# First attention: scores in row groups of 32 and products split around the fifth transpose; second attention: another order of jobs

## The chip, the cores and the metric

The kernel runs on one core of a Trainium2 chip. The metric is the time of one execution on the device in microseconds (us). One more execution was taken by the hardware profiler; all rows below come from it.

## The reference

Two layers work on 64 sequences of 128 tokens with 128 features, and a context of 77 tokens for each sequence. Each layer is a cross attention with 16 heads and a mixture of experts, each behind a layer norm and added to its input:

```python
x = x + _L0_xattn_ref(_layernorm(x), ctx_1024, ctx_1024, ...)      # heads of 8 features
x = x + _L0_ffn_ref(_layernorm(x), ...)                            # 8 experts, all summed, one gate
x = x + _L1_xattn_ref(_layernorm(x), ctx_1024, ctx_1024, mask, ...)  # heads of 64 features
x = x + _L1_ffn_ref(_layernorm(x), ...)                            # 8 experts, the two best of each token
# an attention, in short:
qh, kh, vh = heads(q @ Wq), heads(k @ Wk), heads(v @ Wv)
attn = softmax(einsum('bnhc,bmhc->bhnm', qh, kh) * scale)          # 128 x 77 scores per head
out = einsum('bhnm,bmhc->bnhc', attn, vh).reshape(B, N, -1) @ Wo + bo
```

## The kernel before, in words

Four stages follow one another: `first_attention`, `dense_experts`, `fused_attention` (the second attention) and `routed_experts`. Each engine runs a list of instructions written out by hand, in order; semaphores join them. A product that wants full precision is made of three matmuls (`passes`, lines 58 to 62): high by high, high by low, low by high part.

**First attention.** Sequences go in 16 groups of four. A unit is one sequence and eight of its heads, so there are 128 units, two per sequence; unit n has group n // 8, sequence n // 2 % 4 in it, and u = n % 2 says which heads. The loops over n on PE, ACT, DVE and POOL run over steps; step n of PE (lines 665 to 675) holds, in this order: the first four `transposes` of unit n - 1 into the bank PT, the `scores` of unit n + 1, the five `values` products of unit n - 2, the `last_transpose` of unit n - 1 (into PT again), and the `fronts` of the step: what the next group needs (context, keys, values, queries), and what the last one leaves (output product, new norm, gate logits). Fronts are set by number of step in lines 114 to 133; steps with n % 8 = 7 have none.

For the scores, queries lie turned, features on partitions: 64 partitions (8 heads of 8) per unit. The keys `kbd` are block-diagonal: on the 64 rows of a unit there are 8 x 77 columns, and only a head's own 8 rows hold its keys, the rest is zero (cleared once by `clear`, line 315). `spread_keys` (line 244) writes them with 16 DMAs per group. `scores` (line 622) takes two halves of four heads (308 columns), one bank each, three matmuls on 64 rows for each.

DVE takes maxima and subtracts them (`softmax`, line 472), ACT takes the exponential (line 364), and `turned` (line 369) copies PT out twice: after the first four transposes (line 373) and after the fifth (line 375). ACT's order in a step is: exponential of unit n, both copies of unit n - 1, copies of the step's fronts. `transposes` waits until the copy of the fifth is done (line 639), `last_transpose` until the copy of the first four is done (line 645), `values` until both are done for its own unit, a step earlier.

**Second attention.** Here a unit is one sequence and eight heads too, but four units of one half (eight heads of a group of four sequences) follow each other: half = n // 4. The keys and values of half h + 1 are made while half h runs. A job ("k", half, h) makes one head's keys for four sequences, copied by ACT (high part, line 1043) and DVE (low part, line 1156). A job ("v", half, t, q) makes values of four heads for rows t of the stacked context; ACT alone copies it out (line 1050). The jobs' results go through four banks by turns (R, with `ring_done`). `jobs_of` (line 716) says which jobs stand in which of the four steps i; for half h, i = 0 is the step that makes the first scores of half h - 1, and i = 3 the last step before the first scores of half h, which wait for all eight keys (line 1452). PE's step (lines 1503 to 1516): scores of n + 1 (two mask matmuls, six others), four transposes of n - 1, two jobs, fifth transpose, the other jobs, values of n - 1. ACT's step: copy of the four transposes, copy of the first job, exponential of n + 1, copy of the fifth transpose, copies of the other jobs. DVE's step (lines 1344 to 1369): residual of n - 2, statistics where due, softmax of n + 1, low part of the first job, sums, low parts of the other jobs, what is due of norm and routing. POOL divides by the sums (`weigh`), and sends tokens.

SP carries the values through DRAM (`flatten`, line 907): it waits until both jobs of a t are copied out, stores them, waits until they have landed (line 916), and loads them as the value products need them, before it goes on. `inputs` (line 897) loads the mask and the context of a group on the same queue.

The routing of the second mixture is prepared here: ("rt", g) turns the new norm of group g, ("lg", g) makes its logits, `route_a` to `route_e` choose experts and slots for a chunk of two or four groups, and POOL sends the chunk's rows, two (or three) per step, each an indirect DMA. What is not sent by the last step is sent behind the loop (line 1000), ahead of the root for the last group (line 1002).

## Time and profile before

| | us |
|---|---|
| median of three runs | 2283.46 (2281.19 to 2284.2) |
| the profiled execution | 2290.36 |
| its span, first to last instruction | 2288.6 |
| PE busy | 1984.9 (87%) |
| PE's weight loader busy | 1651.7 (72%) |
| DVE (VectorE) busy | 1631.4 (71%) |
| ACT (ScalarE) busy | 1059.8 (46%) |
| POOL busy | 719.4 (31%) |

Engines: PE is the matmul engine, PEld its loader of stationary operands, which works ahead of PE; SPq is the queue from which DMAs are issued. An L_ name is a tile of the running attention, L62 is line 62 of the kernel. A row of a timeline gives start, duration, engine, line and operation; in brackets stands the idle time of the engine before it and what ended it ("issue" means nothing that the profile shows). A matmul's duration has its way through the array in it, so the distance between starts is what counts. Waits are given as us in total, times, and the longest.

### The profile page before, as it was taken

How to read it: one execution, taken by the hardware profiler on the slowest of the kernel's cores; microseconds unless marked ns; L12 is line 12 of the kernel's file. 1: busy time of each engine (PE TensorE's matmuls, PEld its weight loads, DVE VectorE, ACT ScalarE, POOL GpSimd, SP SyncE). 2: the span in 40 equal slices, each digit the busy share in tenths (PEclk: the TensorE clock that was granted, in tenths of full speed). 3: DMA queues.
4: the chain of work that ended last, by engine and by line, in shares of the span. 5: the costliest groups of instructions: out<-in, count | busy, mean ns of one | idle time of the engine just before them, and what ended most of it. 6: DMA issues, size and time to landing. Idle time of an engine off the chain costs nothing. (4 is left out here: it accounts for less than half of the span.)

```text
span 2288.6 us, 36173 instructions
## 1 busy us (share of the span) xinstructions
PE 1984.9 (87%) x11726; PEld 1651.7 (72%) x11726; DVE 1631.4 (71%) x3467; ACT 1059.8 (46%) x2067; POOL 719.4 (31%) x711
## 2 busy tenths in 40 slices
PE   5999999995898999967999899899998179999991
PEld 4888888884666777756888788788877157777770
DVE  4667777773887777745888888888888247777775
ACT  2444544442444444424555455455554046556550
POOL 3222222221332000001223364264265514444441
PEclk9989999997999999978999999999999589999995
DMA  2111111120994000023444354344444156666656
GB/s 45 29 28 29 32 32 32 31 53 2 393 398 168 0 0 0 0 46 102 123 125 123 111 143 124 113 134 135 119 130 114 33 174 213 218 200 208 210 187 220
DMA packets 349320, 261.83 MB, mean 114 GB/s; under 512 B 89494, under 2 KB 308890, under 8 KB 343969
## 3 DMA queue, kind: packets, MB, share of 16 engines
q1 hardware_dynamic: 322768, 206.87, 31.5%
q10 hardware_dynamic: 17296, 35.94, 4.1%
q0 software_dynamic: 9088, 16.94, 2.3%
q8 instruction: 87, 1.43, 0.3%
q14 instruction: 81, 0.66, 0.1%
HBM read 141.78 MB, written 111.83 MB: 111 GB/s over the span
## 5 line engine op out<-in xcount | busy, mean ns | idle before, releaser
L1993 ACT ACTIVATE E_G<-E_U,B 128x512 f32<-128x512 f32 x256 | 176.5, 689 | 232.0 <-PE E_U L62 230.1
L952 POOL TENSOR_TENSOR L_Pm<-L_Pm,L_inv 128x616 f32<-128x616 f32 x128 | 155.7, 1217 | 312.6 <-DVE L_inv L1176 311.9
L1674 POOL DMA_INDIRECT slots_out<-E_YS,E_XI x156 | 167.5, 1074 | 255.9 <-DVE E_YS L1707 218.0
L60 PE MATMUL E_Y<-E_GP,E_W 128*128 128x512 f32 x412 | 177.4, 431 | 47.0 <-DVE E_GP L1963 36.1
L1692 DVE SCALAR_TENSOR_TENSOR E_G<-E_U,E_BI,E_SL 128x512 f32<-128x512 f32 x156 | 117.1, 751 | 114.7 <-ACT E_SL L1742 92.9
L1963 DVE TENSOR_TENSOR E_GP<-E_G,E_GP 128x512 fp32r<-128x512 f32 x256 | 191.8, 749 | 8.8
L1062 ACT COPY L_PTs<-L_PT 128x512 f32<-128x512 f32 x128 | 75.2, 587 | 264.1 <-PE L_PT L1469 262.4
L1490 PE MATMUL L_Y<-L_VF,L_PTs 128*128 128x128 f32 (+1 forms) x1280 | 175.1, 280 | 20.2 <-ACT L_PTs L1067 20.1
L1490 PEld LDWEIGHTS L_Y<-L_VF,L_PTs 128*128 128x128 f32 (+1 forms) x1280 | 161.1, 192 | 37.7 <-ACT L_PTs L1067 25.9
L658 PE MATMUL L_O<-L_VB,L_PTs 128*128 128x72 f32 (+1 forms) x1280 | 177.5, 286 | 0.4 <-ACT L_PTs L375 0.4
L658 PEld LDWEIGHTS L_O<-L_VB,L_PTs 128*128 128x128 f32 (+1 forms) x1280 | 158.5, 197 | 23.8 <-issue 23.8
L1742 ACT ACTIVATE E_SL<-E_U,E_BI 128x512 f32<-128x512 f32 x156 | 107.5, 689 | 142.3 <-PE E_U L62 77.3
L62 PE MATMUL E_Y<-E_GP,E_W 128*128 128x512 f32 x412 | 165.1, 401 | 0.0
L61 PE MATMUL E_Y<-E_GP,E_W 128*128 128x512 f32 x412 | 164.6, 400 | 0.0
L60 PEld LDWEIGHTS E_Y<-E_GP,E_W 128*128 128x128 f32 x412 | 78.3, 190 | 113.7 <-DVE E_GP L1963 52.7
L1961 DVE CAST E_GP<-E_G 128x512 fp32r<-128x512 f32 x256 | 119.4, 466 | 55.2 <-ACT E_G L1993 54.4
L476 DVE TENSOR_REDUCE L_top<-L_S 128x8 f32<-128x616 f32 x128 | 102.2, 798 | 65.7 <-PE L_S L62 65.7
L977 POOL DMA_INDIRECT slots_in<-L_shared,L_POS x128 | 126.5, 988 | 44.0 <-issue 32.0
L1163 DVE TENSOR_REDUCE L_top<-L_S 128x8 f32<-128x616 f32 x128 | 101.8, 795 | 52.9 <-PE L_S L62 52.7
L60 PE MATMUL E_U<-E_XT,E_W 128*128 128x512 f32 x312 | 130.8, 419 | 3.1 <-DMA E_W<-weight_parts 2.8
L1056 ACT ACTIVATE L_Pm<-L_Pm 128x616 f32<-128x616 f32 x128 | 91.9, 718 | 83.9 <-DVE L_Pm L1167 83.9
L375 ACT COPY L_PTs<-L_PT 104x128 f32<-104x128 f32 x128 | 34.1, 266 | 199.9 <-PE L_PT L646 199.9
(253 smaller groups left out, 5772.7 us busy)
## 6 DMA issues: line engine op xcount, KB each, us to landing
E_W<-weight_parts SPq DMA_DIRECT2D x39, 1024.0 KB, 6.0
slots_in<-E_blank ACTq DMA_DIRECT2D x1, 35100.0 KB, 139.2
L_VF<-values_flat SPq DMA_DIRECT2D x128, 256.0 KB
E_W<-weight_parts SPq DMA_DIRECT2D x39, 512.0 KB, 6.9
values_flat<-L_VR SPq DMA_DIRECT2D x64, 308.0 KB
E_XI<-slots_in SPq DMA_DIRECT2D x39, 260.0 KB, 2.8
E_YI<-slots_out SPq DMA_DIRECT2D x16, 512.0 KB, 6.6
L_VF<-values_flat SPq DMA_DIRECT2D x128, 52.0 KB
```

The source lines that it names most:

```text
L60: nc.tensor.matmul(out, left[0], right[0], start=start, stop=False)
L61: nc.tensor.matmul(out, left[0], right[1], start=False, stop=False)
L62: return nc.tensor.matmul(out, left[1], right[0], start=False, stop=stop)
L658: last = pe.matmul(O[:, u * HH * VW:(u + 1) * HH * VW], PTs[0:rows, n % 2, c, :], VB[0:rows, g % 2, j, c, :, u, :], start=c == 0, stop=c = ...
L952: nc.gpsimd.tensor_tensor(p, p, inv[:, n % PB].unsqueeze(2).to_broadcast([P, HH, KL]), ALU.mult).then_inc(p_done, 1)
L977: nc.gpsimd.indirect_dma_start(prep.XS, bass.IndirectOffsetOnAxis(ap=POS[:, k, g0 * GB + b:g0 * GB + b + 1], axis=0), XN[:, c % 2, b, k, : ...
L1490: last = pe.matmul(Y[:, j * P:(j + 1) * P], PTs[0:rows, n % 2, c, :], VF[0:rows, n % FB, c, :], start=False, stop=s == 1 and c == CH - 1, ...
L1674: nc.gpsimd.indirect_dma_start(prep.YD, bass.IndirectOffsetOnAxis(ap=XI[:, i % XB, j, P:P + 1].bitcast(U32), axis=0), YS[i % 2][:, j, :], ...
L1692: nc.vector.scalar_tensor_tensor(G[:, n % 2, :], U[:, n % 2, 1, :], BI[:, i % XB, NC + c:NC + c + 1], SL[:, n % 2, :], ALU.add, ALU.mult). ...
L1961: nc.vector.tensor_copy(GP[0][:, c % 4, :], G[:, c % 4, :]).then_inc(h_done, 1)
L1963: nc.vector.tensor_tensor(GP[1][:, c % 4, :], G[:, c % 4, :], GP[0][:, c % 4, :].bitcast(F32), ALU.subtract).then_inc(l_done, 1)
L1993: nc.scalar.activation(G[:, c % 4, :], U[:, c % 4, :], ACT.Gelu, bias=dense.B1[:, c:c + 1]).then_inc(g_done, 1)
```

## The change

In the first attention `kbd` gets half the columns: on 32 rows (four heads) stand 4 x 77 columns, and the other half of a unit's heads uses the same columns on the next 32 rows. `scores` makes the same six matmuls of 308 columns on 32 rows, by turns for the two halves, each half with its own row group and its own bank. `values` is cut in two: chunks 0 and 1 stand ahead of `last_transpose`, chunks 2 to 4 behind it. In the second attention the jobs of a half are put in another order: keys end one step earlier, and the last step makes values only. The norm's turning and the logits for routing, the routing of a chunk and its sending start two steps later. SP asks for the inputs of a group five steps earlier, and flattens values in steps 0, 2 and 3 of a half.

```diff
@@ -161,7 +161,7 @@
         three = sb("three", [P, P], BF16)
         cx = sb("cx", [KL, GB, P])
         kst = sb("kst", [P, 2, KW], F32R)
-        kbd = [sb(f"kbd{i}", [P, 2, GB, HW], F32R) for i in range(2)]
+        kbd = [sb(f"kbd{i}", [P, 2, GB, 4 * KL], F32R) for i in range(2)]
         VS = sb("VS", [KL, GB, HH, 2, VW])
         VB = sb("VB", [P, 2, GB, CH, HH, 2, VW])
         Pm = sb("Pm", [P, PB, HW])
@@ -249,7 +249,7 @@
                         sp.wait_ge(cleared[g], 3 - g)
                     for head in range(NH):
                         rows = slice(DH * head, DH * head + DH)
-                        sp.dma_start(kbd[g % 2][rows, :, :, head % HH * KL:(head % HH + 1) * KL].bitcast(F32),
+                        sp.dma_start(kbd[g % 2][rows, :, :, head % 4 * KL:(head % 4 + 1) * KL].bitcast(F32),
                                      kst[rows].rearrange("p t (b k) -> p t b k", k=KL).bitcast(F32)
                                      ).then_inc(kbd_loaded[g % 2], 16)
 
@@ -626,11 +626,12 @@
                         pe.wait_ge(kbd_loaded[g % 2], 16 * NH * (g // 2 + 1))
                     if n >= 2:
                         pe.wait_ge(sub_done, n - 1)
-                    rows = slice(64 * u, 64 * u + 64)
-                    x = [x[rows, (g * GB + j) * P:(g * GB + j + 1) * P] for x in XT]
-                    for q in range(2):
-                        last = passes(nc, S[:, n % 2, q, 0:4 * KL], x,
-                                      [kbd[g % 2][rows, i, j, 4 * KL * q:4 * KL * (q + 1)] for i in range(2)])
+                    at = (g * GB + j) * P
+                    for i, (x, k) in enumerate(((0, 0), (0, 1), (1, 0))):
+                        for q in range(2):
+                            rows = slice(64 * u + 32 * q, 64 * u + 32 * q + 32)
+                            last = pe.matmul(S[:, u, q, 0:4 * KL], XT[x][rows, at:at + P], kbd[g % 2][rows, k, j, :],
+                                             start=i == 0, stop=i == 2)
                     last.then_inc(s_full, 1)
 
                 def transposes(n):
@@ -646,18 +647,19 @@
                     pe.transpose(PT[0:LASTROWS, 0:P], Pm[:, n % PB, (CH - 1) * P:HW], const.ident[:]
                                  ).then_inc(pt_full, 1)
 
-                def values(n):
+                def values(n, chunks):
                     g, j, u = n // 8, n // 2 % GB, n % 2
                     if n % 8 == 0:
                         pe.wait_ge(vb_loaded[g % 2], 16 * len(PIECES) * (g // 2 + 1))
                     if n >= 2:
                         pe.wait_ge(norm_done, n // 2)
                     pe.wait_ge(pt_done, 2 * n + 2)
-                    for c in range(CH):
+                    for c in chunks:
                         rows = P if c < CH - 1 else LASTROWS
                         last = pe.matmul(O[:, u * HH * VW:(u + 1) * HH * VW], PTs[0:rows, n % 2, c, :],
                                          VB[0:rows, g % 2, j, c, :, u, :], start=c == 0, stop=c == CH - 1)
-                    last.then_inc(val_done, 1)
+                    if CH - 1 in chunks:
+                        last.then_inc(val_done, 1)
 
                 for key in fronts[-1]:
                     front(key)
@@ -668,9 +670,11 @@
                     if n + 1 < NU:
                         scores(n + 1)
                     if 2 <= n <= NU + 1:
-                        values(n - 2)
+                        values(n - 2, (0, 1))
                     if 1 <= n <= NU:
                         last_transpose(n - 1)
+                    if 2 <= n <= NU + 1:
+                        values(n - 2, (2, 3, 4))
                     for key in fronts.get(n, ()):
                         front(key)
 
@@ -715,9 +719,13 @@
 
     def jobs_of(half, i):
 
-        if i == 3:
-            return [("k", half, 6), ("k", half, 7)]
-        return [("k", half, 2 * i), ("v", half, i, 0), ("k", half, 2 * i + 1), ("v", half, i, 1)]
+        if i == 0:
+            return [("k", half, 0), ("v", half, 0, 0), ("k", half, 1), ("v", half, 0, 1)]
+        if i == 1:
+            return [("k", half, 2), ("v", half, 1, 0), ("k", half, 3), ("k", half, 4)]
+        if i == 2:
+            return [("k", half, 5), ("v", half, 1, 1), ("k", half, 6), ("k", half, 7)]
+        return [("v", half, 2, 0), ("v", half, 2, 1)]
 
     TROWS = [P, P, GB * KL - 2 * P]
     PIECES = [[(0, 77, 0, 0), (77, 51, 1, 0)], [(0, 26, 1, 51), (26, 77, 2, 0), (103, 25, 3, 0)], [(0, 52, 3, 25)]]
@@ -735,10 +743,10 @@
     routing = {}
     sending = {}
     for g in range(NG - 1):
-        schedule(8 * g + 12, ("rt", g))
-        schedule(8 * g + 13, ("lg", g))
+        schedule(8 * g + 14, ("rt", g))
+        schedule(8 * g + 15, ("lg", g))
     for c, (g0, groups) in enumerate(CHUNKS[:-1]):
-        at = 8 * (g0 + groups) + 6
+        at = 8 * (g0 + groups) + 8
         for i, part in enumerate("abc"):
             routing[at + i] = (part, c)
         schedule(at + 3, ("cnt", c))
@@ -927,12 +935,13 @@
                 for t in range(3):
                     flatten(0, t)
                 flatten(1, 0)
+                inputs(1)
                 for n in range(NU):
-                    if n % 8 == 0 and n // 8 + 1 < NG:
-                        inputs(n // 8 + 1)
-                    half, t = (n + 1) // 4 + 1, (n + 1) % 4
-                    if half < 2 * NG and t < 3:
-                        flatten(half, t)
+                    if n % 8 == 3 and n // 8 + 2 < NG:
+                        inputs(n // 8 + 2)
+                    half, i = (n + 1) // 4 + 1, (n + 1) % 4
+                    if half < 2 * NG and i != 1:
+                        flatten(half, max(i - 1, 0))
 
             @block.gpsimd
             def _(pool):
```

## Rows read from the trace of the kernel before

**Rows 1.** Stretches: length; busy (count) of PE, PEld, DVE, ACT, POOL; clock; DMA; GB/s.
```profile
33.00:529.00 496.00, 479.60 (x3471) 418.27 (x3470) 345.82 (x791) 234.34 (x483) 129.14 (x148) 0.99 0.18 32
...
1046.00:1775.00 729.00, 663.60 (x4593) 583.87 (x4592) 603.51 (x1377) 373.84 (x859) 311.47 (x303) 0.99 0.44 124
...
1775.00:1830.00 55.00, 9.11 (x58) 7.69 (x56) 14.40 (x59) 3.37 (x8) 29.10 (x32) 0.59 0.11 34
```

**Rows 2.** Waits in the first attention: who waited for whom, us, times, longest.
```profile
PEld L_PT L641 <- issue: 26.5, 79, 0.7
...
PEld L_S L60 <- issue: 22.0, 125, 0.3
```

**Rows 3.** Timeline of the weight loader in one step of the first attention.
```profile
286.92 0.42 PEld L641 LDWEIGHTS L_PT<-ident,L_Pm 128*128 128x128 f32 x4
...
287.50 0.18 PEld L60 LDWEIGHTS L_S<-L_kbd,XT 64*128 64x128 f32 x1 [0.17 <-issue]
...
287.61 0.19 PEld L61 LDWEIGHTS L_S<-L_kbd,XT 64*128 64x128 f32 x1
...
287.75 0.18 PEld L62 LDWEIGHTS L_S<-L_kbd,XT 64*128 64x128 f32 x1
...
288.17 0.18 PEld L62 LDWEIGHTS L_S<-L_kbd,XT 64*128 64x128 f32 x1
...
288.55 1.19 PEld L658 LDWEIGHTS L_O<-L_VB,L_PTs 128*128 128x128 f32 x10 [0.19 <-issue]
...
289.61 0.18 PEld L646 LDWEIGHTS L_PT<-ident,L_Pm 128*104 128x104 f32 x1
...
290.41 0.31 PEld L641 LDWEIGHTS L_PT<-ident,L_Pm 128*128 128x128 f32 x3 [0.62 <-issue]
```

**Rows 4.** Timeline, first attention: ScalarE in that step and behind a front.
```profile
290.03 0.27 ACT L375 COPY L_PTs<-L_PT 104x128 f32<-104x128 f32 x1 [1.78 <-PE L_PT L646]
...
313.15 0.48 PEld L641 LDWEIGHTS L_PT<-ident,L_Pm 128*128 128x128 f32 x4 [0.16 <-issue]
...
313.47 0.59 ACT L362 CAST XT<-L_R 128x512 fp32r<-128x512 f32 x1 [0.44 <-PE L_R L62]
...
313.95 0.72 ACT L367 ACTIVATE L_Pm<-L_Pm 128x616 f32<-128x616 f32 x1
...
314.57 0.58 ACT L373 COPY L_PTs<-L_PT 128x512 f32<-128x512 f32 x1
```

**Rows 5.** Waits in the second attention, PE and its weight loader.
```profile
PEld L_S L1459 <- issue: 29.9, 31, 1.2
...
PE L_S L1459 <- DVE L_K L1156: 21.6, 25, 1.0
...
PEld L_Y L1490 <- ACT L_PTs L1067: 25.4, 29, 2.6
...
PEld L_R L1419 <- DVE L_K L1156: 9.3, 12, 1.5
```

**Rows 6.** Waits of the SP queue over the whole span.
```profile
SPq L922 <- DMA values_flat<-L_VR: 430.6, 96, 7.6
...
SPq L912 <- ACT L_VR L1050: 41.6, 15, 7.3
```

**Rows 7.** Timeline at the end of a half in the second attention.
```profile
1223.96 0.30 PEld L1490 LDWEIGHTS L_Y<-L_VF,L_PTs 104*128 104x128 f32 x2 [0.42 <-ACT L_PTs L1067]
...
1224.74 0.43 DVE L1156 TENSOR_TENSOR L_K<-L_R,L_K 128x308 fp32r<-128x308 f32 x1
...
1225.39 0.10 PEld L1459 LDWEIGHTS L_S<-L_mb,ident_bf 128*128 128x128 bf16 x1 [1.13 <-issue]
```

**Rows 8.** Timeline behind the last unit of the second attention.
```profile
1788.47 0.96 POOL L977 DMA_INDIRECT slots_in<-L_shared,L_POS  x1 [0.30 <-issue]
...
1789.74 0.95 POOL L977 DMA_INDIRECT slots_in<-L_shared,L_POS  x1 [0.30 <-issue]
...
1791.80 1.11 DVE L1211 TENSOR_SCALAR L_shared<-X,MV,L_rstd 128x128 f32<-128x128 f32 x4 [8.97 <-POOL L_rstd L957]
```

## The prediction

> **What bounds the kernel now.** The table of busy time by stretch comes first: the change touches the first attention (496 us) and the second (729 us, with its routing tail of 55 us) [rows 1]. In both PE is busy over 90% of the stretch and the granted clock is 0.99 of full speed, that is the 2.4 GHz level, so PE's own order is what to read; VectorE has 345.82 of 496 us in the first, but 603.51 of 729 us in the second [rows 1].
>
> Next the waits of the first attention. PE's weight loader stood still 26.5 us before the four transposes of a unit (79 times) and 22.0 us before the scores (125 times) [rows 2]. The timeline of one step (one unit's turn in PE's loop) shows why [rows 3]: transposes at 286.92, scores from 287.50, the ten weight loads of the five value products from 288.55, the fifth transpose at 289.61, the next transposes at 290.41, 0.62 us of them idle. In between stands ScalarE's copy of the fifth transpose, 290.03 to 290.30 [rows 4]; the transposes write the same bank and start 0.11 us after it. So a step without other PE work ("front") behind the fifth transpose waits 0.62 us for a copy that PE itself released late; a short front hides part of it.
>
> In the second attention the list of waits names the late work: 29.9 us (31 times) before the mask matmuls that open the scores, 21.6 us of it at PE put down to VectorE's low part of the keys; 9.3 us before the routing transposes; 25.4 us before the last value chunk, for ScalarE's copy [rows 5]. The timeline of the last step of a half shows two of these: the last chunk waits 0.42 us, and the low part of key 7 runs 1224.74 to 1225.17 while PE stands still 1.13 us until 1225.39 [rows 7]. The SP queue must be read too: it spends 430.6 us waiting for its own stores of the values (96 times, 4.5 us each), and waits for ScalarE's value copies only 41.6 us [rows 6]. The rest of its time is one serial chain, so the second attention can shrink by about 42 us before that queue sets the pace.
>
> **First attention, the split of the products.** It removes no instruction. The fifth transpose moves in front of three products, six loads at (289.61 - 288.55)/10 = 0.106 us [rows 3], 0.64 us earlier; its copy needs 289.61 to 290.30 plus 0.11 = 0.80 us [rows 3, 4], and the remaining products and its own load now cover 0.64 + 0.11 = 0.75 us of that. So nearly all of the 26.5 us before the transposes goes [rows 2]: 25 us. The price: the fifth transpose now waits sooner for the copy of the first four. In a step behind a front that ScalarE must copy, that copy ends at 314.57 + 0.58 = 315.15, 2.00 us after the step's start at 313.15 [rows 4]; PE arrives after 0.65 (transposes, drain) + 1.05 (scores) + 0.43 (two products) = 2.13 us, so as things stand the wait is just covered. Behind it in PE's queue are three products and the fronts; nobody else needs them sooner. If that cover is gone, each 0.1 us earlier is worth nothing there.
>
> **First attention, the scores.** Six matmuls of 308 columns stay, on 32 rows instead of 64, alternating between two row groups and two banks. No row shows 32-row matmuls, so bounds. Now first score load to first product load is 288.55 - 287.50 = 1.05 us, loads 0.11 us apart, then 0.14 us, paced by the matmuls [rows 3]. Upper end: loads and matmuls of the two groups overlap fully, three pairs at 0.14 us: the last load's matmul starts at 0.11 + 0.28 instead of 0.78, 0.39 us saved. Middle: matmuls overlap but weights still go in one after another at 0.106 us, the pace of the products: four intervals from 0.14 to 0.11, 0.12 us saved. Lower end: no overlap, nothing saved; below that lies the slower rival. I take the middle, because 0.106 us is the fastest load pace of any row here. It counts in the five of eight steps where the copy is not the limit: 0.12 x 5 x 16 groups = 9.6 us, less some for VectorE, whose softmax then ends after the step's end in the two steps with short fronts: 7 us. Full overlap gives about 15 us, since the copy at 2.00 us then binds nearly everywhere. By the Trainium skill, TensorE: Matmul & The Clock Gate, Part 3, matmuls on distinct row groups start some 4 ns apart (four tiles gained 3.07 times); by that rule the upper end would hold, and no row here tests it.
>
> Clearing half the block-diagonal keys costs nothing either way: POOL is busy 129.14 of 496 us [rows 1]. The 16 spreading DMAs per group keep their bytes and place on the SP queue. First attention: 25 + 7 = **32 us** less, bounds 22 and 41.
>
> **Second attention, the order of jobs.** Per half the same eight key and six value jobs. Keys end one step earlier, and the last step holds two value jobs, which ScalarE alone copies out. So the scores of the next half find all keys: 29.9 us go [rows 5]. The routing transposes move two steps on, into that light step, away from banks held by key parts, and their input has been ready for three steps: 9.3 us go. There they also stand between the fifth transpose and the products, which covers the 0.42 us [rows 7] in some 15 of the 29 waits of its row [rows 5]: 6 us; the longer ones of that row, up to 2.6 us, belong to the routing computation, and stay. Gross 45 us. Against it: in two of four steps VectorE now has three key parts of 0.43 us [rows 7] and in one none; it is busy 83% of the stretch, so in the steps that also hold statistics its softmax comes up to 1 us later, and the exponential stands ahead of the last copy in ScalarE's queue. And SP allows 42 us [rows 6]. I take 36 us, with 15 and 42 as ends. The input loads (two DMAs) are issued five steps earlier on the SP queue, past value stores that wait behind them 0.9 us at most per group; the value stores have several steps until their use, and nothing waits for them sooner.
>
> **The tail pays.** Routing and sending start two steps later, and two sends belong to a step, so four sends that ran before the last steps now come after the loop, ahead of POOL's last root. Sends follow each other at 1789.74 - 1788.47 = 1.27 us; VectorE has already stood still 8.97 us for that root [rows 8]. Nothing hides them: 4 x 1.27 = **5 us** more. Second attention net: 36 - 5 = **31 us**.
>
> **The sum.** 32 + 31 = 63 us. The profiled execution took 2290.36 us (span 2288.6), so 2227 us there; it lies 6.9 us above the median 2283.46, and from the median the forecast is **2220 us**.
>
> **The rivals.** (1) Full overlap of the row groups: first attention 40, total 71, 2212 us. For it: separate banks and row groups; against it: no load pace under 0.106 us [rows 3]. (2) No overlap: first attention 25, total 56, 2227 us. (3) VectorE takes the place of the late keys: where its softmax slips, the last copy and so the products slip; 0.35 us in each of four heavy steps of 15 groups takes 21 us back, total 42, 2241 us. For it speaks 83% busy, against it that its other waits for PE in the light steps give room. (4) Slower: each change of row group inside a unit's scores drains the array as the change between 64 and 128 rows does, 0.17 us in front of the scores and 0.19 us behind them [rows 3]. Five more changes cost 5 x 0.17 = 0.85 us per unit and nothing hides them, since PE then binds in every step: 0.85 x 128 = 109 us, less the split's 25 us and the second attention's 31 us: 2283.5 + 53 = 2336 us. It decides from 56/(5 x 128) = 0.09 us per change on. Against it: a unit's two banks are already written one after the other without such a gap, and loads there follow at 0.14 us [rows 3]; but no row changes group within a unit. By the Trainium skill, TensorEngine Tiling (Array Packing), Key Properties, a change of tiling mode drains and a change of tile alone does not: the 0.17 us agree with the first half, and the second half would rule this rival out.
>
> **How the numbers follow.** Forecast 47%, full overlap 15%, no overlap 15%, VectorE 15%, drains 8%, of which 2% so small that the gain is just eaten. The range takes full overlap together with the 42 us that SP allows (2283.5 - 41 - 42 + 5 = 2205) and no overlap together with VectorE (2283.5 - 25 - 10 = 2249), widened a little upwards for the lower end of 15 us: 2204 to 2254. Only the drains lie outside. Faster by over 0.2% (4.6 us, about what a measurement of this kernel can tell from no change): 0.92; within 0.2%: 0.02; slower: 0.06.
>
> **What the profile of the changed kernel will show.** The first attention's stretch is some 32 us shorter, PE idle before the transposes nearly gone, and in its place a small idle before the fifth transpose put down to the copy of the first four. From the first score load to the first product load about 0.93 us: 0.66 means full overlap, 1.05 none, over 1.5 drains. In the second attention no idle before the mask matmuls put down to VectorE's keys; SP's wait for ScalarE down from 41.6 us to a few. At the end VectorE's wait for POOL's root grows from 8.97 to about 14 us. The forecast is wrong if VectorE's softmax starts late in the steps with three keys and PE waits for the last copy in each of them, or if the score interval grows.

## The result, and the profile after

The changed kernel takes **0.9856 times** the time before (95% interval 0.9812 to 0.9899), which is 2250.6 us beside 2283.46: faster, but by 33 us where 63 were forecast (2220), and only just inside the range of 2204 to 2254. One thing has to be known to read this number: the ratio rests on the three of its seventeen executions that lost least clock (2238.1, 2248.1 and 2271.3 us), and in the median of sixteen timed executions the changed kernel is the slower one, 2310.4 us (2238.1 to 2418.7) against 2285.1 (2281.2 to 2322.7). The long times go with a low granted clock: 0.922 over the whole execution at 2238.1 us, 0.835 at 2418.7, 0.947 in the profiled execution before.

The profile shown here is one of the long executions: 2394.72 us, span 2392.9. That makes it the right one to look at, because it shows where the time goes. Lines have moved: transposes are now L642, the fifth one L647, scores L633, products L659, and everything in the second attention stands 9 lines further down.

The slices of the span come first (the page's second part; PEclk in tenths of full speed):

```profile
PE   5999999999959889999589999999999449999991
PEclk9855555555679999999699999999999669999996
```

PE is busy throughout slices 2 to 11, and its clock is at half of the full rate in slices 3 to 10. That is the first attention. The stretches that answer to [rows 1], in the same columns:

```profile
33.00:673.00 640.00, 634.38 (x3465) 552.97 (x3467) 347.42 (x788) 232.66 (x482) 129.35 (x148) 0.61 0.14 25
1188.00:1872.00 684.00, 652.01 (x4571) 582.29 (x4569) 579.68 (x1372) 376.90 (x859) 306.71 (x299) 0.98 0.47 132
1872.00:1935.00 63.00, 12.67 (x84) 11.22 (x82) 16.87 (x62) 4.45 (x10) 33.73 (x36) 0.58 0.11 34
```

The second attention is shorter, as forecast, at the clock it had. The first has the same work in 640 us instead of 496, at 0.61 instead of 0.99. Finer stretches of it show two levels and a cycle:

```profile
62.00:105.00 43.00, 42.30 (x360) 36.10 (x360) 32.97 (x71) 23.47 (x50) 8.32 (x10) 1.00 0.19 36
105.00:146.00 41.00, 41.00 (x200) 35.66 (x199) 20.53 (x47) 14.44 (x30) 8.32 (x10) 0.50 0.13 23
146.00:149.00 3.00, 3.00 (x30) 2.82 (x27) 1.76 (x3) 0.61 (x2) 0.00 (x0) 1.00 0.18 27
149.50:190.00 40.50, 40.50 (x196) 35.16 (x195) 20.54 (x47) 14.04 (x29) 8.32 (x10) 0.50 0.12 21
190.50:193.50 3.00, 3.00 (x29) 2.81 (x26) 1.76 (x3) 0.51 (x2) 0.00 (x0) 1.00 0.18 28
```

The clock's records begin with a rise at 60.6 us. Before it the rows count the clock as full, but the steps are as slow as at the lower level (steps 4 and 5 take 5.23 and 5.55 us, as they do there later). From 60.6 to 105 us PE runs at the 2.4 GHz level. Then the clock falls to the 1.2 GHz level, rises for some 3 us about 41 us later and falls again. This goes on for eleven such rises, until the fronts thin out at 627 us. PE did not stand still for it: it is busy all the time in the low rows, and the longest idle of its loader in the ten us ahead of the first fall is 0.23 us. A group of eight steps takes 44.40 us in this state, against 30.67 before.

Adding up both traces by stage (first starts of a line's instructions; us):

| stage | before | after | difference |
|---|---|---|---|
| first attention, first to last score load | 502.3 | 646.9 | +144.6 |
| from there to the second attention's first scores (experts) | 519.8 | 517.8 | -2.0 |
| second attention, 125 steps | 719.5 | 673.6 | -45.9 |
| last steps, last routing and sends | 73.3 | 81.6 | +8.3 |
| second experts | 447.5 | 446.9 | -0.6 |
| sum | | | +104.4 |

The sum is the difference of the spans (2392.9 - 2288.6 = 104.3). So the second attention did what it should, and the first lost more than the whole change had to give, in this execution. How much the first would have gained at its full clock only the experiments can tell.

At the full clock the loader's timeline of one step reads (answers to [rows 3]):

```profile
97.14 0.44 PEld L633 LDWEIGHTS L_S<-L_kbd,XT 32*128 32x128 f32 x6 [0.17 <-issue]
97.76 0.52 PEld L659 LDWEIGHTS L_O<-L_VB,L_PTs 128*128 128x128 f32 x4 [0.18 <-issue]
98.37 0.13 PEld L647 LDWEIGHTS L_PT<-ident,L_Pm 128*104 128x104 f32 x1
98.44 0.74 PEld L659 LDWEIGHTS L_O<-L_VB,L_PTs 128*128 128x128 f32 x6
...
102.35 0.13 PEld L647 LDWEIGHTS L_PT<-ident,L_Pm 128*104 128x104 f32 x1 [0.23 <-ACT L_PTs L373]
```

From the first score load to the first product load it is 97.76 - 97.14 = 0.62 us, where it was 1.05 and the forecast said 0.93: the row groups overlap fully. The idle of 0.17 and 0.18 us in front of the scores and behind them is what it was, and there is none between the groups. The last row, of the next step, shows the small new idle before the fifth transpose that the forecast named.

In the second attention the waits (columns as in [rows 5]) that answer to those:

```profile
PEld L_Y L1499 <- ACT L_PTs L1076: 21.4, 18, 2.6
...
PEld L_S L1468 <- issue: 0.5, 3, 0.2
```

The late keys are gone (29.9 to 0.5 us), and the routing transposes, now L1428, stand in the list no more (9.3 us before). SP's wait for ScalarE's copies, 41.6 us in [rows 6], is 0.9 us at one place; its chain of value stores is somewhat longer than before (430.6):

```profile
SPq L930 <- DMA values_flat<-L_VR: 448.2, 96, 8.2
```

And the tail (answers to [rows 8]):

```profile
1894.75 0.96 POOL L986 DMA_INDIRECT slots_in<-L_shared,L_POS  x1 [0.30 <-issue]
1895.74 1.05 POOL L966 TENSOR_TENSOR L_rstd<-L_ve,minus_half 128x4 f32<-128x4 f32 x1
1896.82 0.86 DVE L1220 TENSOR_SCALAR L_shared<-X,MV,L_rstd 128x128 f32<-128x128 f32 x3 [13.77 <-POOL L_rstd L966]
```

VectorE waits 13.77 us for POOL's root, 8.97 before; about 14 was forecast.

### The profile page after: what moved, and what is told of

It is laid out like the page before. It is cut to its first block and busy times, and to the rows that moved or that the text cites. A ratio compares the mean times of both kernels' runs of the same rounds, so it can differ in the third digit from the quotient of the medians.

```text
span 2392.9 us, 36298 instructions
## 1 busy us (share of the span) xinstructions
PE 2129.1 (89%) x11726; PEld 1785.8 (75%) x11726; DVE 1613.3 (67%) x3467; ACT 1062.6 (44%) x2067; POOL 714.2 (30%) x711
## 5 line engine op out<-in xcount | busy, mean ns | idle before, releaser
L659 PEld LDWEIGHTS L_O<-L_VB,L_PTs 128*128 128x128 f32 (+1 forms) x1280 | 256.3, 287 | 35.1 <-issue 33.2
L659 PE MATMUL L_O<-L_VB,L_PTs 128*128 128x72 f32 (+1 forms) x1280 | 280.3, 373 | 0.5 <-DVE L_On L468 0.2
L476 DVE TENSOR_REDUCE L_top<-L_S 128x8 f32<-128x616 f32 x128 | 102.0, 797 | 75.6 <-PE L_S L633 75.0
L986 POOL DMA_INDIRECT slots_in<-L_shared,L_POS x128 | 126.6, 989 | 44.4 <-issue 32.4
L633 PE MATMUL L_S<-L_kbd,XT 32*128 32x308 f32 x768 | 130.5, 466 | 7.2 <-DMA L_kbd<-L_kst 7.2
L458 DVE TENSOR_TENSOR XT<-L_R,XT 128x512 fp32r<-128x512 f32 (+1 forms) x80 | 51.9, 648 | 122.2 <-ACT XT L362 100.4
L1182 DVE TENSOR_REDUCE L_den<-L_Pm 128x8 f32<-128x616 f32 x128 | 101.7, 795 | 39.6 <-ACT L_Pm L1065 39.5
```

Of the source, the lines that this page charges most:

```text
L633: last = pe.matmul(S[:, u, q, 0:4 * KL], XT[x][rows, at:at + P], kbd[g % 2][rows, k, j, :], start=i == 0, stop=i == 2)
L659: last = pe.matmul(O[:, u * HH * VW:(u + 1) * HH * VW], PTs[0:rows, n % 2, c, :], VB[0:rows, g % 2, j, c, :, u, :], start=c == 0, stop=c = ...
L986: nc.gpsimd.indirect_dma_start(prep.XS, bass.IndirectOffsetOnAxis(ap=POS[:, k, g0 * GB + b:g0 * GB + b + 1], axis=0), XN[:, c % 2, b, k, : ...
```

## The experiments

**Which part loses the clock?** The first four kernels take the change apart. Theory A put the low clock down to the 32-row scores; rival B to dense packing as such; rival C to the chip.

**1. The change with the scores of before.**

```diff
-                    for i, (x, k) in enumerate(((0, 0), (0, 1), (1, 0))):
-                        for q in range(2):
-                            rows = slice(64 * u + 32 * q, 64 * u + 32 * q + 32)
...
+                    rows = slice(64 * u, 64 * u + 64)
+                    for q in range(2):
+                        last = passes(nc, S[:, n % 2, q, 0:4 * KL], x, ...)
```

> The change with its scores put back to the form of before (six matmuls on 64 rows, one bank after the other, and the wide key tile); the split of the products and the new job order stay. Theory A (the 32-row scores are what lets TensorE's granted clock fall to the 1.2 GHz level, 0.54 in the first attention of the changed kernel's profile): granted clock of the first attention back at 0.95 or more, and the time is that of before less the split's 25 us and the 37.5 us that the second attention lost in the changed kernel's trace (743.6 to 706.1 us from its first scores to VectorE's last wait): 2283 - 62 = 2221 us. Rival B (any order that packs TensorE more densely lets the clock fall): clock below 0.8 in the first attention and 2240 to 2420 us. Rival C (a disturbance of the chip, not of the kernel): clock and spread as for the kernel before that runs beside it.

Measured: median 2219.1 us (2206.5 to 2268.0, four executions), ratio 0.9668 [0.9592, 0.9744]. The sum of split and job order holds. But its trace is no clean picture: its first rise to the 2.4 GHz level came only at 144.6 us, the clock was low again from 148.0 to 161.6 us, and it fell twice later, for 6.8 us each, right behind a step n%8 = 3.

**2. Row groups alone.**

```diff
-                        last = passes(nc, S[:, n % 2, q, 0:4 * KL], x, ...)
+                            last = pe.matmul(S[:, u, q, 0:4 * KL], XT[x][rows, at:at + P], kbd[g % 2][rows, k, j, :],
+                                             start=i == 0, stop=i == 2)
```

> The kernel before with only the scores changed to row groups of 32 and two banks by turns (products whole, old job order). Theory A: the clock falls to the 1.2 GHz level for long stretches of the first attention; every us at that level costs about 0.4 us (a group of eight steps takes 44.4 us there against 25.6 us ahead of the fall), so that the time is the 2240 to 2420 us of the changed kernel plus about 62: 2300 to 2480 us, widely spread. Rival B: clock as before, and the 0.43 us shorter score interval shows: 128 x 0.25 = 32 us less, 2251 us. Rival C: as before, within the spread of the kernel beside it.

Measured: 2225.1 us (2218.5 to 2239.8), ratio 0.9703 [0.9657, 0.9749]. Theory A falls: with 32-row scores and nothing else the clock stays up from 61.5 to 460.9 us, where it falls behind the gate products of step 123 (n%8 = 3), and the gain is nearly eight times the 7 us that the forecast gave this part beside the split. Eight steps take 27.30 us, against 30.67.

**3. The split alone.**

```diff
-                        values(n - 2)
+                        values(n - 2, (0, 1))
                     if 1 <= n <= NU:
                         last_transpose(n - 1)
+                    if 2 <= n <= NU + 1:
+                        values(n - 2, (2, 3, 4))
```

> The kernel before with only the fifth transpose moved between the value products. Prediction's step: the 26.5 us idle before the transposes go, 25 us less: 2258 us, clock as before (theory A). Rival B: the denser order alone lets the clock fall, below 0.9 over the first attention, and the time is 2260 to 2400 us.

Measured: 2264.0 us (2255.7 to 2281.3), ratio 0.9887 [0.9811, 0.9963]. Eight steps take 29.04 us. The group of the four transposes in the first attention (count; busy, mean; idle before, releasers):

```profile
L641 PEld LDWEIGHTS L_PT<-ident,L_Pm 128*128 128x128 f32 x488 | 59.3, 149 | 2.4 <-issue 0.4
```

The idle of 26.5 us [rows 2] is gone, and the clock stays up from 86.1 to 471.8 us, where it falls for 10.3 us. Rival B falls with it.

**4. The job order alone**, that is everything of the change in the second attention, of which the core is:

```diff
-        if i == 3:
-            return [("k", half, 6), ("k", half, 7)]
-        return [("k", half, 2 * i), ("v", half, i, 0), ("k", half, 2 * i + 1), ("v", half, i, 1)]
+        if i == 0:
+            return [("k", half, 0), ("v", half, 0, 0), ("k", half, 1), ("v", half, 0, 1)]
...
+        return [("v", half, 2, 0), ("v", half, 2, 1)]
```

> The kernel before with only the second attention's job order changed (with its routing and sending two steps later and the input loads moved). The first attention is untouched, so its clock is 0.99 by every theory. From the changed kernel's trace 37.5 us less: 2246 us; by the prediction's own sum 31 us less: 2252 us. If VectorE's three-key steps took the gain back, 2273 us.

Measured: 2250.1 us (2245.6 to 2253.4), ratio 0.9815 [0.9771, 0.9859]. Its 125 steps take 673.9 us, its tail 81.5, as in the changed kernel. Its times scatter by 8 us. Rival C is answered by the kernel before: it never went above 2322.7 us in the sixteen executions that belong to the result.

So each part gains alone, and neither of the first attention's two parts costs the clock alone. **5. Row groups and job order without the split** asks whether the two together do (theory D):

```diff
-                        values(n - 2, (0, 1))
+                        values(n - 2)
                     if 1 <= n <= NU:
                         last_transpose(n - 1)
-                    if 2 <= n <= NU + 1:
-                        values(n - 2, (2, 3, 4))
```

> The change without the split of the products: row groups in the scores and the new job order. The runs before this one: row groups alone took a group of eight steps from 30.67 to 27.30 us (54 us over the stage), job order alone 37 us. Theory D (the low clock of the changed kernel needs split and row groups together): both gains add, 2283 - 54 - 37 = 2192 us, granted clock of the first attention 0.95 or more. Rival A (32-row scores with the new order are enough): clock below 0.8 there, 2240 us or more.

Measured: 2192.8 us (2182.6 to 2212.6), ratio 0.9604 [0.951, 0.9699]. Both gains add, as theory D has it. This is the change without its split, and by the ratios it is 58 us faster than the change. Its trace holds the full clock from 94 us to the end of the first attention, at 27.3 us for eight steps.

The split even costs something beside the row groups. The changed kernel ran only one group of eight steps with all its fronts at the full clock, steps 12 to 19. The first transposes of this group and of the next, and below them the same of steps 20 and 28 of kernel 5:

```profile
76.97 0.47 PEld L642 LDWEIGHTS L_PT<-ident,L_Pm 128*128 128x128 f32 x4
104.84 0.69 PEld L642 LDWEIGHTS L_PT<-ident,L_Pm 128*128 128x128 f32 x4
...
120.36 0.47 PEld L642 LDWEIGHTS L_PT<-ident,L_Pm 128*128 128x128 f32 x4
147.66 0.47 PEld L642 LDWEIGHTS L_PT<-ident,L_Pm 128*128 128x128 f32 x4
```

That is 27.87 us with the split and 27.30 without.

**What drops the clock in the changed kernel?** In every trace so far in which it fell inside the loop, it fell between the last 1.5 us of a step n%8 = 3 and 1.8 us into the next. Step 3 carries the twelve gate products (L_GW, a weight load of 128 x 128 for 8 columns each) and four transposes; step 4 begins with four more. Theory W: this stretch, with its loads for few columns and its transposes, makes the clock fall. Rival P: the length of the group of eight steps decides. Rival B as above.

**6. Two more matmuls per unit**, and **7. two more transposes per unit**, ahead of the scores:

```diff
+                    for q in range(2):
+                        pe.matmul(S[:, u, q, 0:4 * KL], XT[0][:, at:at + P], kbd[g % 2][:, 0, j, :], start=True, stop=True)
```

```diff
+                    for q in range(2):
+                        pe.transpose(S[:, u, q, 0:P], XT[0][:, at:at + P].bitcast(F32), const.ident[:])
```

> The changed kernel with two more matmuls ahead of each unit's scores (128 rows, 308 columns, into the same banks; the scores overwrite them, so nothing of the output changes). They cost about 2 x 0.13 = 0.26 us per step, 33 us over the stage, if the clock stays where it was. Theory W (the clock falls because too little of PE's time in the steps n%8 = 3 and 4 is streaming of products: weight loads for 8 columns and transposes fill them): the fall at 105 us does not come, clock of the first attention above 0.9, time 2283 - 74 - 37 + 33 = 2205 us. Rival P (it is the length of the group of eight steps alone: at the low clock rise and fall come back every 44.37 us and the group takes 44.40, so the kernel never leaves the cycle): the group becomes longer, the cycle breaks, and the time is about the same 2205 to 2250 us; the next kernel separates the two. Rival B (dense packing as such): the clock is low as in the changed kernel, 2270 to 2450 us.

> As the last kernel, but the two added operations per unit are transposes of 128 x 128 (overwritten likewise), of about the same length, 0.11 us each by their load pace, 28 us over the stage. Theory W, if transposes count like products: as the last kernel, about 2200 us; if they do not count, the steps become poorer: clock as low as in the changed kernel or lower, 2290 to 2480 us. Rival P (length of the group alone): the cycle breaks as in the last kernel, 2200 to 2250 us. Rival B: low clock, 2270 to 2450 us.

Measured: 2210.7 us (2207.6 to 2246.3), ratio 0.9674 [0.965, 0.9698], with the matmuls, and 2236.2 us (2217.2 to 2254.3), ratio 0.9729 [0.9684, 0.9774], with the transposes. The first attention of the two, matmuls first:

```profile
33.00:520.00 487.00, 482.61 (x3701) 427.52 (x3697) 340.31 (x788) 231.13 (x480) 129.43 (x148) 0.94 0.18 33
```

```profile
33.00:520.00 487.00, 481.87 (x3659) 426.49 (x3658) 338.01 (x782) 228.53 (x474) 129.46 (x148) 0.87 0.18 33
```

Doing more work made the kernel faster, in both forms. It hardly lengthens the steps: at the full clock eight of them take 28.13 us with the matmuls and 27.94 with the transposes, 27.87 without: the added work goes for the most part into time in which PE waited for ScalarE's copy ahead of the fifth transpose (a wait that both traces show no more). After the first rise (at 96.3 and 46.4 us in the two traces), with matmuls the clock was low for 58 us in six falls, with transposes for 126 us in nine. Each fall came in the last 1.6 us of a step n%8 = 3, at the gate products or right behind them. Theory W in its strict form (no fall) was wrong for the matmuls, and so was the claim that transposes would be of no use: both kernels left the low level again within 3.4 to 44.4 us, as rival P says. The matmuls seem to have helped more, but the intervals of the two ratios just overlap.

**8. The gate products in the empty step.**

```diff
-        fronts.setdefault(8 * g + 19, []).append(("lg", g))
+        fronts.setdefault(8 * g + 23, []).append(("lg", g))
...
-            for i, part in ((20, "a"), (25, "b"), (33, "c")):
+            for i, part in ((24, "a"), (27, "b"), (33, "c")):
```

> The changed kernel with one front moved: the twelve gate products of 8 columns go from step n%8 = 3, which also holds four transposes, to step n%8 = 7, which holds no front (their readers, parts a and b of the gates, four and two steps later). PE's work is the same. Theory W: in all traces so far the clock fell within the last 1.5 us of step 3 or the first 1.8 us of step 4; without the gate products there it does not fall, clock of the first attention above 0.9, and the full gain shows: 2283 - 74 - 37 = 2172 us. Rival P: the length of the group at the low clock is unchanged (44.4 us), so the kernel is caught as before, 2240 to 2420 us. Rival B: the same, 2240 to 2420 us.

Measured: 2217.6 us (2211.4 to 2239.0), ratio 0.9743 [0.9669, 0.9817]. The loader's timeline at the first fall:

```profile
115.47 0.19 PEld L60 LDWEIGHTS L_R<-L_GW,XT 128*128 128x128 f32 x1
115.58 0.19 PEld L61 LDWEIGHTS L_R<-L_GW,XT 128*128 128x128 f32 x1
115.69 0.24 PEld L62 LDWEIGHTS L_R<-L_GW,XT 128*128 128x128 f32 x1
115.87 0.72 PEld L642 LDWEIGHTS L_PT<-ident,L_Pm 128*128 128x128 f32 x4
116.92 0.76 PEld L633 LDWEIGHTS L_S<-L_kbd,XT 32*128 32x128 f32 x6 [0.33 <-issue]
```

and the stretches around it and the next fall:

```profile
54.50:115.50 61.00, 59.83 (x499) 50.73 (x498) 48.92 (x108) 34.19 (x72) 16.61 (x20) 1.00 0.19 33
116.00:132.50 16.50, 16.50 (x85) 14.55 (x85) 7.64 (x17) 5.07 (x12) 4.15 (x5) 0.50 0.15 35
133.00:235.00 102.00, 99.55 (x836) 85.24 (x834) 81.77 (x197) 56.19 (x115) 32.17 (x37) 1.00 0.19 32
235.50:248.50 13.00, 13.00 (x68) 11.69 (x68) 6.82 (x16) 4.40 (x10) 3.49 (x5) 0.50 0.17 42
```

The falls moved with the gate products: all five now lie at the end of step 7 or within 2 us behind it, none in step 3 or 4 (the fifth, at 498.1 us, stands at the end of the loop, where the clock falls in nearly every kernel). The low stretches inside the loop are 13.7 to 17.1 us long, and each of the first three ends in a rise that holds for over 100 us. The steps seen whole at the low level (0, 1 and 2) take 4.83, 5.14 and 6.97 us, in the changed kernel 4.98, 5.14 and 6.97, so its group would be about as long there, and yet it was not caught. That speaks against rival P, though no group of it ran at the low level as a whole. At the full clock eight steps take 27.34 us, which corrects the expectation of 2172: that rested on 26.0 us of an early group, which has neither the gate products nor the transposes in front of them yet.

**9. Eight of the twelve gate products left out.**

```diff
-                            last = passes(nc, R[:, bank, j * NE:(j + 1) * NE], [x[:, j * P:(j + 1) * P] for x in xt],
-                                          [w[:] for w in GW])
+                            last = pe.matmul(R[:, bank, j * NE:(j + 1) * NE], xt[0][:, j * P:(j + 1) * P], GW[0][:],
+                                             start=True, stop=True)
```

> The changed kernel with eight of the twelve gate products of a group left out (only the first of the three passes over each batch stays, so the gate's low parts are missing). Theory W (those weight loads for 8 columns each, next to eight transposes, are the stretch that loses the clock): after its first rise the clock stays at the 2.4 GHz level or falls only seldom, granted clock of the first attention above 0.9; a group takes 26.5 to 27.3 us, so 2180 to 2195 us with the 37 us of the second attention. Rivals P and B (length of the group, dense packing): the packing is as dense as in the changed kernel, so the clock is low and the time 2240 to 2420 us.

Measured: 2186.1 us (2177.2 to 2199.9), ratio 0.958 [0.9536, 0.9624]. From the first rise at 59.9 us to the end of the first attention the clock does not fall once:

```profile
60.00:462.00 402.00, 390.72 (x3243) 330.10 (x3240) 323.64 (x752) 223.03 (x464) 121.47 (x139) 1.00 0.21 38
```

The order is as dense as in the changed kernel, its eight steps are 26.99 us long. So in this order the fall hangs on the gate products: they carry it to another step when they move, and take it with them when most of them go. They are not enough by themselves: kernels 2 and 5 hold all twelve and keep the clock for 399 us.

**10. Does the overlap need the turns?**

```diff
-                    for i, (x, k) in enumerate(((0, 0), (0, 1), (1, 0))):
-                        for q in range(2):
+                    for q in range(2):
+                        for i, (x, k) in enumerate(((0, 0), (0, 1), (1, 0))):
```

> Row groups and new job order without the split (2192.8 us), with the loop over the two row groups put outside: three matmuls on the first group and bank, then three on the second. Theory T (the turns let a matmul of one group start while the other streams: in the traces a unit's six score loads take 0.44 us instead of 0.87): the interval from first score load to first product load goes from 0.62 back to about 1.05 us, a step without a front from 3.07 to 3.49 us, time 2192.8 + 54 = 2247 us. Rival (32-row loads or matmuls are shorter in themselves): interval 0.62, 2193 us.

Measured: 2203.5 us (2191.4 to 2231.7), ratio 0.9622 [0.9576, 0.9668]. In its trace, steps of one length with kernel 5:

```profile
322.51 0.42 PEld L642 LDWEIGHTS L_PT<-ident,L_Pm 128*128 128x128 f32 x4 [0.62 <-issue]
323.10 0.45 PEld L633 LDWEIGHTS L_S<-L_kbd,XT 32*128 32x128 f32 x6 [0.17 <-issue]
323.73 1.19 PEld L659 LDWEIGHTS L_O<-L_VB,L_PTs 128*128 128x128 f32 x10 [0.18 <-issue]
```

The interval is 0.63 us and eight steps take 27.34, against 0.62 and 27.30 by turns. Theory T falls. The rival, that 32-row matmuls are shorter in themselves, asks for the same 0.62 us, but the trace decides against it. The six matmuls start in pairs, at 323.10 and 323.11, 323.35 and 323.36, 323.49 and 323.50 us. From pair to pair it is 0.14 us, as from one 64-row matmul to the next in the kernel before, and behind the first pair each takes 0.30 us, as there. Those of the changed kernel start in pairs too (97.14 twice, 97.39 twice, 97.52 and 97.53). The records don't name a matmul's rows, but the reading that fits is that a matmul of the second group runs beside one of the first in either order, and that it is enough that the halves stand on different rows. Where its time is above kernel 5's, the clock was low for longer (in the trace from 446 us on, for 116 us).

**11 and 12. A version that keeps the gains.** Kernel 5 with POOL's last root and copy ahead of the sends that are left over, and then with the split only where the step has no front or a short one:

```diff
+                root2(NG - 1)
+                twin(NG - 1)
                 for c, i in sending.get(NU, ()):
                     send(c, i)
-                root2(NG - 1)
-                twin(NG - 1)
```

```diff
+                    cut = 2 if n % 8 in (7, 0) else 5
                     if 2 <= n <= NU + 1:
-                        values(n - 2)
+                        values(n - 2, range(cut))
                     if 1 <= n <= NU:
                         last_transpose(n - 1)
+                    if 2 <= n <= NU + 1 and cut < CH:
+                        values(n - 2, range(cut, CH))
```

> Row groups and new job order without the split, and behind the loop of the second attention POOL's last root and copy go ahead of the sends that are left over. In the changed kernel VectorE waits 13.77 us for that root; nine sends of 1.26 us stand before it. If the sends then lie beside the last routing computation, which takes 14.9 us from the root to the first send that needs it: 2192.8 - 11 = 2182 us and VectorE's wait about 3 us. If the sends only move behind the routing and hold up the last sends: 2193 us.

> The last kernel with the split of the products only in the steps n%8 = 7 (no front) and 0 (short front). In the traces at the 2.4 GHz level the split takes a step without a front from 3.07 to 2.40 us and the one with the short front from 3.07 to about 2.9, while it makes the steps with long fronts up to 0.3 us longer (4.13 to 4.45 in step 3). If the clock stays: 16 x (0.67 + 0.17) = 13 us less than the last kernel, 2169 us. Rival (the group is no longer 27.3 us long, and the clock falls in step 3 as in the changed kernel): 2200 to 2350 us.

Measured: 2186.6 us (2171.2 to 2199.5, six executions), ratio **0.9558** [0.9517, 0.9599], and 2183.7 us (2166.2 to 2203.2), ratio 0.9573 [0.9529, 0.9616]. VectorE's wait for the root in kernel 11:

```profile
DVE L_shared L1217 <- POOL L_rstd L963: 1.4, 1, 1.4
```

It falls from 13.8 to 1.4 us, and the tail from 81.6 us in kernel 5 to 69.5: 12 us where 11 were expected. Against the times of kernel 5 this can't be told: a lucky or unlucky clock in the first attention moves them by more. The same holds for kernel 12, whose steps 7 shrink from 3.07 to 2.40 us and whose eight steps take 26.7, but whose clock fell twice for 6.8 us; its steps 0 did not shrink as expected (3.13 us). Both beat the changed kernel and the kernel before.

## Why the prediction was right and wrong

**The split: 25 us forecast, 26 found alone, and 9 lost beside the row groups.** Alone it takes eight steps from 30.67 to 29.04 us, 1.63 x 16 = 26 us, by the mechanism described. Beside the row groups eight steps take 27.87 us with it and 27.30 without, 0.57 x 16 = 9 us more. The price that the forecast named is what eats it. PE now comes to the fifth transpose before ScalarE has copied the first four, 0.09 to 0.26 us early in seven steps of eight (kernel 9), and the fronts behind the products start later: step 3 with its gate products is 4.13 us without the split and 4.45 with it, while the step without a front goes from 3.07 to 2.40. The forecast saw that the cover was thin (2.00 against 2.13 us), and then took 0.12 us off the scores in the next paragraph without asking what that did to the cover. Full overlap takes 0.43 off, so PE arrives after 1.70 us and waits.

**The scores: 7 us forecast beside the split, 19 found there, and 54 alone.** The term that failed is the interval: the middle case took the product loads' pace of 0.106 us as the fastest that loads can follow; the interval of 0.62 us shows full overlap, which stood as a rival at 15%. The rule of the Trainium skill, TensorE: Matmul & The Clock Gate, Part 3, that matmuls on distinct row groups run beside each other, agrees with these 0.62 us; it deserved more weight than a pace read from loads that all use the whole array. The other term held: the gain was said to count only where the copy of the first four transposes is not the limit, and full overlap was put at 15 us because that copy would bind nearly everywhere. Beside the split eight steps went from 29.04 us (kernel 3) to 27.87, 1.17 x 16 = 19 us; the full 0.43 us came through in step 7 alone, 0.08 to 0.26 in steps 1 to 6, and nothing in step 0. Together split and scores are thus worth 2.80 x 16 = 45 us at the full clock, where 32 were forecast and 41 was the bound.

What the forecast did not ask is whether this limit is there without the split. It is not: then the transposes wait for the copy of the fifth, which comes behind the scores in PE's queue, so that copy moves with them. In kernel 2 a step without a front fell from 3.49 to 3.07 us, by the full 0.42, though it still waits for the copy. All eight steps gained, 3.37 us together, 54 us over the stage. So at the full clock the scores without the split are the better change, by 9 us.

**The drains (rival 4) do not exist.** The idle in front of and behind the scores stays at 0.17 and 0.18 us, and six loads on changing rows take 0.44 us. The sentence of the Trainium skill, TensorEngine Tiling (Array Packing), Key Properties, holds in both halves.

**The job order: 36 us forecast, 45.9 found.** The late keys, the routing transposes and part of the last copy went as listed (29.9 to 0.5, 9.3 to none, 25.4 to 21.4 us); the copy gave 4 instead of 6. The deduction for VectorE's three-key steps was wrong: rival 3 didn't come. SP's limit of 42 us was none either, its wait for ScalarE just vanished. The gross sum of 45 was the right one.

**The tail: 5 us forecast, 8.3 found.** The wait for the root grew by 4.8 us, as worked out. From the start of step 125 to that wait another 3.6 us were added, in the last steps, where the routing now stands that moved two steps on; I had no term for that, and what exactly takes them was not singled out.

**The clock: no term at all.** Without the split the gains add up to 2192.8 us (kernel 5). The changed kernel at the full clock would stand some 9 us above that, near 2202, since its eight steps are 0.57 us longer. In the profiled execution it lost some 200 us to the lower level: 542 us between the first fall and the last rise hold 12.2 groups of 44.40 us, which at 27.87 us would have taken 340. The range held the result because the parts were worth some 20 us more than forecast, and a loss of clock of some 50 us that was not foreseen went against that; it was not right for its reasons. The 0.99 of [rows 1] was taken to say that the clock sets no limit. It should have been asked how the clock came by it. The trace before also has a stretch at the lower level, and it too begins in a step 3, right behind the gate products:

```profile
115.70:129.40 13.70, 13.70 (x56) 12.02 (x56) 6.33 (x15) 3.92 (x9) 4.15 (x5) 0.50 0.18 22
```

**What stays open.** That the clock falls at the gate products is shown by kernels 8 and 9, with one trace each. Why it then comes back for good in the other kernels, and in the changed kernel only for 3 us at a time, is not. What the trace shows is that the cycle of fall and rise repeats every 44.37 us and the group of eight steps takes 44.40 there, so that each rise meets the same place of step 3, ahead of the gate products; kernels 6 and 7, in which the group is longer, and kernel 8, in which the gate products lie elsewhere, did not stay in it. That agrees with a meeting of place and length, but no kernel changed the length of the group alone. Nor was it settled why row groups without the split pass the same gate products for 399 us at the full clock (kernels 2 and 5) and still fall there now and then (kernel 11, from 99.8 us, for 41 us; kernel 10 from 446 us; kernel 2 from 460.9 us).

## What to carry to other kernels

Before an order is packed more densely, look for the stretch of the loop in which TensorE mostly loads weights for few columns or transposes: a profile with no idle can still lose half its clock there, and moving or mixing that stretch may be worth more than the idle that was removed. Measure each part alone and the parts together: here two parts that each gained did not add, and leaving the smaller one out took the gain from 33 to some 90 us. When a limit is named as the reason why a shorter step would not count, ask which part of the change puts that limit there, and whether the limit's own start moves with the step.

## What the hardware showed that was not expected

- Two row groups of 32 rows overlap fully whatever the order of the program: six matmuls of 308 columns with six loads in 0.62 to 0.63 us with the idle behind them, by turns or one group after the other, against 1.05 us on 64 rows. The matmuls start in pairs, 0.01 us apart at most.
- A TensorE whose weight loader has not been idle for more than 0.36 us at a time since 62 us falls to the 1.2 GHz level at 105 us, in the eight transposes behind twelve products of 8 columns (changed kernel). Two full matmuls more per step, pure waste, made the kernel faster than the one without them: 0.9674 against 0.9856 of the time before.
- The level can hold itself: eleven times in a row the clock rose for 3 us at the same place of a step n%8 = 3 and fell again.
- When the first rise comes is not the same from execution to execution: between 44.7 and 144.6 us from the start of the span in these traces, also for kernels with the same first attention (86.1 us in kernel 3, 144.6 in kernel 1). Until then steps run at the lower level's pace (5.15 us for a step that later takes 3.07, in kernel 5).
